# Another order of the pieces of tensor work within a slot of the attention stage

**Profiler page.** One profiled execution on the slowest core, in us unless ns is written; L12 is line 12 of the kernel. 1 busy time (PEld: TensorE's weight loads), 2 busy tenths in 40 slices (PEclk: granted clock), 3 DMA queues, 4 the chain that ended last, 5 costly groups with the idle time before them and its releaser, 6 DMA issues. The chain is left out here.

```text
span 1590.9 us, 29799 instructions
## 1 busy us (share of the span) xinstructions
PE 1252.7 (79%) x9076; PEld 860.4 (54%) x9078; DVE 998.8 (63%) x2707; ACT 791.8 (50%) x1788; POOL 828.9 (52%) x1489
## 2 busy tenths in 40 slices
PE   2888888888888888888888881379988888889850
PEld 1544444445444444444444440369887778788750
DVE  3656555565556556555555535877776667677658
ACT  0244444444444444444444452378666666667630
POOL 1244344444344435444434456516888888888860
PEclk9999999999999999999999995599999999999985
DMA  3313313332332332333232213201111111111119
GB/s 86 97 47 111 105 53 102 106 98 67 103 91 67 107 109 60 99 102 95 73 103 86 66 40 97 81 6 38 43 41 40 40 40 40 40 41 40 41 39 311
DMA packets 153304, 121.24 MB, mean 76 GB/s; under 512 B 84584, under 2 KB 113520, under 8 KB 153200
## 3 DMA queue, kind: packets, MB, share of 16 engines
q1 hardware_dynamic: 141680, 96.86, 21.5%
q0 software_dynamic: 9216, 18.89, 4.3%
q10 hardware_dynamic: 2304, 4.20, 0.7%
HBM read 71.12 MB, written 48.76 MB: 75 GB/s over the span
## 5 line engine op out<-in xcount | busy, mean ns | idle before, releaser
L519 DVE TENSOR_REDUCE neg_max<-sa 128x2 fp32r<-128x1024 f32 (+3 forms) x512 | 402.0, 818 | 304.6 <-PE sa L364 302.8
L460 ACT ACTIVATE probs<-st 128x384 f32<-128x384 f32 (+1 forms) x768 | 376.4, 525 | 427.0 <-PE st L376 416.7
L309 POOL TENSOR_SCALAR_AFFINE_SELECT probs<-probs 128x128 f32<-128x128 f32 (+1 forms) x768 | 249.0, 330 | 448.2 <-ACT probs L460 435.3
L376 PE MATMUL st<-q_stack,k_pad 128*128 128x256 f32 (+2 forms) x1024 | 296.8, 371 | 113.4 <-ACT probs L460 113.4
L361 PE MATMUL sa<-k_pad,q_stack 128*128 128x256 f32 (+2 forms) x1024 | 284.2, 375 | 13.4 <-DMA k_pad<-k_scratch 10.0
L376 PEld LDWEIGHTS st<-q_stack,k_pad 128*128 128x128 f32 x1024 | 154.8, 190 | 201.9 <-ACT probs L460 200.5
L987 POOL DMA_INDIRECT xg<-xn_scratch,from_row x144 | 168.1, 1167 | 93.3 <-DVE from_row L1130 50.5
L361 PEld LDWEIGHTS sa<-k_pad,q_stack 128*128 128x128 f32 x1024 | 156.3, 192 | 111.0 <-issue 66.0
L389 PE MATMUL pv<-probs,v_aug 128*32 128x512 f32 (+3 forms) x2048 | 191.2, 446 | 0.9 <-DVE o_t L531 0.9
L1000 POOL DMA_INDIRECT y_scratch<-z,to_row x144 | 163.6, 1136 | 36.0 <-issue 35.7
L1034 PE MATMUL up<-xt_hi,w_cur 128*128 128x256 f32 x576 | 172.1, 299 | 3.8 <-ACT xt_hi L1095 2.5
(11 more groups left out here) (173 smaller groups left out, 1588.3 us busy)
## 6 DMA issues: line engine op xcount, KB each, us to landing
q_stack<-q_scratch SPq DMA_DIRECT2D x64, 256.0 KB, 2.7
k_pad<-k_scratch SPq DMA_DIRECT2D x256, 64.0 KB, 2.4
q_scratch<-q_hi SPq DMA_DIRECT2D x32, 256.0 KB, 2.9
k_scratch<-k_hi SPq DMA_DIRECT2D x32, 256.0 KB, 2.8
y<-y_scratch SPq DMA_DIRECT2D x16, 512.0 KB, 5.5
q_scratch<-q_lo SPq DMA_DIRECT2D x17, 256.0 KB, 2.8
k_scratch<-k_lo SPq DMA_DIRECT2D x17, 256.0 KB, 3.1
x_row<-L_attn_x SPq DMA_DIRECT2D x16, 256.0 KB, 3.0
```

Source lines behind the costliest of these rows:

```text
L309: pool.affine_select(out=blk, in_=blk, compare_op=ALU.is_ge, fill=0.0, base=0, pattern=[[0, w], [1, P]], channel_multiplier=-1).then_inc(m ...
L376: last = nc.tensor.matmul(st[:, t % 2, at:at + w], k_pad[:, G * g + j, kk * P:(kk + 1) * P], q_stack[:, g, S - w:S], start=True, stop=True)
L460: nc.scalar.activation(probs[:, n % 2, j, lo:lo + w], st[:, k % 2, at:at + w], ACT.Exp).then_inc(exp_done, 1)
L519: V.tensor_reduce(neg_max[:, n % 2, 0:G * NT].rearrange("p (j i) -> p j i", i=NT) [:, 2 * pair:2 * pair + 2, i], sa[:, k % 2, :, 0:(i + 1) ...
```

**Starting point.**

| what | value |
|---|---|
| time, median of 3 runs (lowest to highest) | 1592.47 us (1589.47 to 1595.94) |
| the profiled execution: its time, its span | 1592.7 us, 1590.9 us |
| TensorE matmuls, busy over the span | 1252.7 us (79%) |
| TensorE matmuls, busy from 500 to 700 us (inside the attention) | 173.56 of 200 us |
| VectorE, ScalarE, GpSimd busy from 500 to 700 us | 116.39, 93.80, 86.73 of 200 us |
| granted TensorE clock from 500 to 700 us | 1.00 of full speed |
| idle time of TensorE just before B steps, over the span | 113.4 us |
| GpSimd busy from 1100 to 1300 us (inside the experts) | 165.74 of 200 us |

**Task.**

```
qkv = einsum('bsd,ndh->bnsh', layernorm(x), W_qkv)       # 16 heads of size 8
q, k, v = split(qkv, 3)
attn = softmax(einsum('bnqh,bnkh->bnqk', q, k) * scale + causal_mask)
out = einsum('bnqk,bnkh->bnqh', attn, v)
x = x + einsum('bds,nhd->bsd', out.reshape(B, -1, S), W_out)
x = x + routed_experts(layernorm(x))                     # the top 2 of 8 experts for each token
```

**Change tried.** Only the list of tokens is changed. In a slot the B steps no longer come in four runs of three: between any two of them stands another single piece of tensor work (an A step, a PV part, at some places a projection or a transpose as well). The tokens that other engines act on move with them; so OT and RC (VectorE's transposition and reciprocal of a group's result) now come before the last A step and the last B step. Every token keeps its group.

```diff
         SLOT = {
-            0: "mT SR AR XL A0 A1 B0 B1 B2 PV0 A2 A3 B3 B4 B5 PV1 V A4 A5 B6 B7 B8 PV2 out A6 A7 B9 B10 B11 PV3 OT RC ON",
-            1: "mT SR A0 A1 B0 B1 B2 PV0 A2 A3 B3 B4 B5 PV1 A4 A5 B6 B7 B8 PV2 ln2 A6 A7 rs2 B9 B10 B11 PV3 OT RC zn ON",
-            2: "mT SR A0 A1 B0 B1 B2 PV0 zT A2 A3 B3 B4 B5 PV1 A4 A5 ln B6 B7 B8 LG PV2 A6 A7 rs1 B9 B10 B11 PV3 OT LGa RC xn ON",
-            3: "mT SR A0 A1 B0 B1 B2 PV0 xT A2 A3 B3 B4 B5 Q PV1 A4 A5 Ql B6 B7 B8 K PV2 A6 A7 Kl ST B9 B10 B11 PV3 OT RC ON",
+            0: "mT SR A0 B0 PV0 B1 A1 B2 AR XL A2 B3 PV1 B4 A3 B5 V A4 B6 PV2 B7 A5 B8 PV3 B9 out A6 B10 OT RC A7 B11 ON",
+            1: "mT SR A0 B0 PV0 B1 A1 B2 A2 B3 PV1 B4 A3 B5 A4 B6 PV2 B7 ln2 A5 B8 PV3 B9 rs2 A6 B10 OT RC A7 B11 zn ON",
+            2: "mT SR A0 B0 PV0 B1 A1 B2 zT A2 B3 PV1 B4 A3 B5 ln A4 B6 PV2 B7 LG A5 B8 PV3 B9 rs1 A6 B10 LGa OT RC A7 B11 xn ON",
+            3: "mT SR A0 B0 PV0 B1 A1 B2 xT A2 B3 PV1 B4 A3 B5 Q A4 B6 Ql PV2 B7 A5 B8 K PV3 B9 A6 B10 Kl ST OT RC A7 B11 ON",
         }
```

**Outcome.** New time over old: 0.9713, so faster.

The kernel after the change took 1545.99 us (median of 4 runs, 1545.47 to 1546.57) against 1590.97 us before (median of 4 runs, 1583.91 to 1595.94). The ratio is 0.9713, with a 95% interval from 0.9691 to 0.9735: 45 us faster. The time lies inside the predicted range, 31 us above the predicted 1515 us.

A forecast was written before the change was run, and what follows sets the result against it. TensorE was taken to set the attention's pace, with a DMA queue chain close behind; of 113 plus some 25 us, 16 times 4.4 us (about 70 us) plus a few, 77 us, would be gained: 1515 us, range 1475 to 1555 us.

The forecast's parts named there:

- these waits: Attention, TensorE before B steps: waits for the exponential of two steps before, 113.4 us over the span; nearly all go.
- The 0.65 us that I gave as the time of an A step: Attention on TensorE: an A step between B steps takes about 0.65 us, stretching their distance beyond 1.16 us.
- 113 us plus some 25 us of emptied array: Attention on TensorE: total held by the waits for the exponential, idle time plus array emptying that the profile books as busy.
- the 0.1 us for each stall: TensorE in the attention: each stall also empties the array, estimated at 0.1 us more per stall.
- a second chain, the DMA queue: Result store, maxima, next slot's key loads: 8.8 us from store to waiting A step; keeps part of the gain.
- the two around the change of residual: Two of a sequence's four slots were to keep their length; the 13.35 us slot cannot shrink much.
- the other two give 2.2 us each: The remaining two of a sequence's four slots were each to become about 2.2 us shorter.
- 4.4 us: Gain per sequence from two shorter slots; 16 times this gives about 70 us.
- the few that I had added: A few us of gain from the rest, added to about 70 us to reach 77 us.
- the store fixed at 4.5 us after the slot's start: DMA queue: the result store at 430.32 us comes 4.5 us after its slot's start at 425.79 us.
- The way to the other side: Key loads and result store fall later, each slot waits over 2 us for keys: 1605 us; slower by over 0.5%: 0.05.

**Why the prediction was right in direction and too low in time.**

The main cause of the outcome: with a piece of other tensor work between any two score steps by key (B in the list of tokens), TensorE hardly waits any more for the exponential of two steps before (the idle time just before these steps fell from 113.4 to 2.4 us). The kernel is 45 us faster, not some 139 us, because the key loads then come too late: they go through one DMA queue behind the result store and the row maxima, and the first maxima step (A) of a slot waits for them, 90.2 us over the span against 10.0 us before. With the key loads issued by ScalarE in the middle of the slot, the new order took 1453.5 us against 1593.0 us for the kernel before; the same move in the old order took 1592.5 us.

- *That these waits are nearly all of TensorE's idle time in the attention, and that the new order removes them*: right. From 60 to 920 us of the kernel before they are 107.6 of 115.7 idle us. With the last part of the value product, the transposition and the reciprocal (PV3, OT, RC) moved alone and the score steps left in runs of three, 113.4 us of idle time stood and the kernel took 1590.0 us. The 0.65 us that I gave as the time of an A step was that of a pair of B steps; a slot's first A step takes 0.73 us, and nothing hung on the difference.
- *That removing them would be worth 113 us plus some 25 us of emptied array*: the sum came out, 1593.0 less 1453.5 us is 139.5 us beside 138 us with the key loads moved to ScalarE, but partly by luck. In the profiled executions TensorE's idle time fell by 90.0 us there, since 30.7 us of idle time stand in front of A steps (13.4 us before), and its busy time by 43.9 us (1252.7 to 1208.8 us) for the same number of matmuls. No run shows the 0.1 us for each stall that I had put down to the emptied array, nor how much of the 43.9 us that is.
- *That a second chain, the DMA queue, lies close behind and takes part of it*: right in mechanism. From the result store to the first maxima step of the next slot passed 8.8 us before and 8.8 us after.
- *That of the four slots of a sequence the two around the change of residual (0 and 1) keep their length, and the other two give 2.2 us each*: this is the step whose sizes failed. Slot 3 gave 2.34 us, as forecast, and slot 0 kept its length (+0.06 us). But slot 2 gave only 0.90 us and slot 1 became 1.04 us longer, so a sequence gave 2.15 us where I had put 4.4 us. Sixteen times the difference is 36 us; the first and last sequences gave some 4 us more than the few that I had added, and 31 us lie between 1515 and 1546 us.
- *Slot 2*: after the wait for keys at its start the granted clock often falls to 0.50 for 3.4 us. With useless matmuls in place of the waits the slot took 11.78 us, 2.56 us less than before the change. I had not thought of the clock. Of the 1.66 us that slot 2 gained by these matmuls a sequence in the middle kept 1.13 us, but the whole kernel took 1540.6 us, only 5 us less; at the start of the attention, where TensorE had little to wait for, it fell 4 us behind. What the clock alone costs the kernel stays open.
- *Slot 0*: it kept its length, though TensorE's work in it became shorter: 2.49 us of waiting for keys took the place, because the work of the queue did not shrink with the slots. In one sequence of the kernel before, the last key load of slot 0 was issued by 422.63 us, 10.7 us after the slot's start at 411.95 us; in one of the kernel after, by 456.94 us, 12.8 us after its start at 444.11 us. There the queue was still storing queries and keys of another sequence (last issue over at 447.33 us), the result store followed at 447.38 us, 3.27 us into the slot instead of 2.06 us, and the maxima needed 3.9 us from the issue of their store to the first load instead of 3.2 us.
- *Slot 1*: I had costed the chain from the result store on, and held the store fixed at 4.5 us after the slot's start. But the store waits for GpSimd's sum into the residual, and that sum for a load of attention output that stands in the same queue right behind slot 0's key loads. From the issue of that load to the first maxima step of slot 2 passed 15.05 us before (424.09 to 439.14 us) and 14.79 us after (458.41 to 473.20 us). Slot 1 began 1.7 us after that issue before and 0.35 us after, since it now starts as soon as the keys just ahead have landed. So the chain fills more of the slot: the store comes 5.4 us into it, and the slot grows from 13.35 to 14.44 us. Over 13 sequences the store came 3.70 us into slot 1 before and 5.35 us after. I had not followed the chain through the slot before.
- *The way to the other side, over 2 us more of waiting in each slot and 1605 us*: it did not come about as a whole, but two of four slots do end in over 2 us of waiting for keys on average (2.49 us before slots 1, 3.02 us before slots 2).

The Trainium skill, "DMA: Bandwidth & Descriptors", section "Issuing engines are not separate DMA queues", says that issuing DMAs from several engines only saves the time to initiate them, usually a small one beside the DMA itself. By this the move of the key loads would bring little. In the new order it brought 92 us, in the old order nothing, and the measurement decides. The moved loads no longer stand in line behind the wait for the maxima to land, which I take to be what counts; a place ahead of that wait in the same queue was not run, so this is not shown.

**What to carry to other kernels.**

When the largest wait of the bounding engine is to be removed, look for the wait that ends second, and follow its whole chain over a full period of the schedule, not over one step: here 139 us were to be had and a DMA queue behind kept 92 us of them. A time that such a chain seems to start from, like the result store here, may itself be set by the chain's last round. Loads that depend on nothing recent should not stand in a queue behind transfers that wait for fresh results; a move that is worth nothing before such a change (1592.5 us) can be worth more than the change itself after it. The stretches of slow clock were here a symptom of waits: filling most of the waits raised the clock of the attention from 0.94 to 0.99 but saved 5 us, removing most of their cause raised it to 0.98 and saved 92 us.

**What the runs showed of the hardware that was not expected.**

A stall of 1.9 us was followed by a granted clock of 0.50 that set in 1.2 us after TensorE had resumed and lasted 3.4 us. The attention of the kernel after has 24 such stretches, 96 us together, though not one after every wait: a wait of 2.42 us that ended at 143.63 us and one of 2.61 us that ended at 293.85 us were followed by none. In the kernel before, whose idle times within the attention were mostly short and frequent (256 waits of at most 0.8 us for the exponential), there is one such stretch, of 6.8 us; it set in 0.7 us after the only wait of over 0.9 us between 60 and 920 us (1.30 us, ended at 210.02 us). The key loads cost ScalarE little: in the kernel that issues them between its exponentials in the new order, with 300 issues over the span, TensorE's waits for the exponential were 2.0 us, beside 1.7 us with the loads on the queue SP.
